# A graph network on one core: TensorE's adjacency loop taken one chunk at a time, and the node network laid out with nodes on partitions

### What does this kernel compute?

```python
def _L0_gnn_ref(x, edge_index, edge_attr, w1a, b1a, w1b, b1b, w2a, b2a, w2b, b2b):
    row, col = edge_index[0], edge_index[1]
    h = jnp.concatenate([x[row], edge_attr], axis=1)
    h = jnp.maximum(h @ w1a + b1a, 0.0)
    h = h @ w1b + b1b
    s = jax.ops.segment_sum(h, col, num_segments=x.shape[0])
    cnt = jax.ops.segment_sum(jnp.ones((col.shape[0],), x.dtype), col, num_segments=x.shape[0])
    agg = s / jnp.maximum(cnt, 1.0)[:, None]
    h2 = jnp.concatenate([x, agg], axis=1)
    h2 = jnp.maximum(h2 @ w2a + b2a, 0.0)
    return h2 @ w2b + b2b

def _L1_gnn_ref(feat, src, dst):          # K = 10, ALPHA = 0.1
    ...
    def step(f, _):
        f = f * src_norm[:, None]
        agg = jax.ops.segment_sum(f[src], dst, num_segments=n)
        f = agg * dst_norm[:, None]
        f = (1.0 - ALPHA) * f + ALPHA * feat0
        return (f, None)
    feat, _ = jax.lax.scan(step, feat, None, length=K)
    return feat

def _L2_gnn_ref(x, edge_index):
    return jax.ops.segment_sum(x[edge_index[0]], edge_index[1], num_segments=x.shape[0])

x = _layernorm(x + _L0_gnn_ref(...), axis=-1)
x = _layernorm(x + _L1_gnn_ref(x, src, dst), axis=-1)
x = _layernorm(x + _L2_gnn_ref(x, edge_index), axis=-1)
x = _layernorm(x + _L3_gnn_ref(...), axis=-1)
```

### Which lines change?

In the propagation stage PE's loop body becomes one chunk: each of the 11 passes is a loop of 14 rounds without a written-out first pair. The product buffer in PSUM and the turned buffer become single. A slot's matmuls are ordered by PSUM bank, and ACT copies the first bank when its matmuls of the chunk are over, the second at the end of the chunk. In the last pass the turn-back comes ahead of the first slot in every chunk, before in the first chunk alone. There are two packed buffers, as before. In the node network the product of the two weight matrices is made once, nodes lie on partitions in the middle, the chunks are written out without a loop, and chunk c's first products stand between the steps of chunk c-1.

```diff
--- before.py
+++ after.py
@@ -952,147 +952,170 @@
 def node_network(nc, k, s):
 
     sb, pb, sem, io = k.sb, k.pb, k.sem, k.io
-    w1b = sb("w1b", [M1, M1], F32, s)
-    count_row = sb("count_row", [M1, DH], F32, s)
-    w2x = sb("w2x", [D, DI], F32, s)
+    w1b = sb("w1b", [M1, DH], F32, s)
+    w1b_t = sb("w1b_turned", [DH, M1], F32, s)
...
         @block.tensor
         def _(pe):
             pe.wait_ge(weights_loaded, 16 * 7)
-            node_pe(pe)
+            nc.tensor.matmul(h_ps[0:DH, 0, 0:M1], w1b[:], k.ident[0:M1, 0:M1], start=True, stop=True).then_inc(w1b_turned, 1)
+            pe.wait_ge(w1b_copied, 1)
+            nc.tensor.matmul(g_ps[0:M1, 0:DI], w1b_t[:], w2g[:], start=True, stop=True).then_inc(both_made, 1)
+            pe.wait_ge(both_copied, 1)
+
+            def turn_and_sum(c):
+                if c > 0:
+                    pe.wait_ge(turned_copied, c)
+                for j in range(CB):
+                    mm = nc.tensor.transpose(place(x_ps, D, j), k.x[:, c * CB + j, :], k.ident[:])
+                mm.then_inc(turned, 1)
+                if c > 0:
+                    pe.wait_ge(before_ready, c)
+                for j in range(CB):
+                    at = (c * CB + j) * P
+                    mm = nc.tensor.matmul(g_ps[:, j * (DI + 1):(j + 1) * (DI + 1)], k.total[0:M1, at:at + P], both[:],
+                                          start=True, stop=True)
+                mm.then_inc(sums_ready, 1)
+
+            def own(c):
+                pe.wait_ge(turned_copied, c + 1)
+                for j in range(CB):
+                    mm = nc.tensor.matmul(xw_ps[:, j * DI:(j + 1) * DI], x_t[:, j * P:(j + 1) * P], w2x[:], start=True, stop=True)
+                mm.then_inc(xw_ready, 1)
+
+            def turn_hidden(c):
+                pe.wait_ge(h2_ready, c + 1)
+                for j in range(CB):
+                    mm = nc.tensor.matmul(place(h_ps, DI, j), h2[:, j, :], k.ident[:], start=True, stop=True)
+                mm.then_inc(h2_turned, 1)
+
+            def out(c):
+                pe.wait_ge(h2_copied, c + 1)
+                if c > 0:
+                    pe.wait_ge(taken, c)
+                for j in range(CB):
+                    mm = nc.tensor.matmul(o_ps[:, j * D:(j + 1) * D], h2_t[:, j * P:(j + 1) * P], w2b[:], start=True, stop=True)
+                mm.then_inc(out_ready, 1)
+
+            for c in range(NCH + 1):
+                if c < NCH:
+                    turn_and_sum(c)
+                if c > 0:
+                    turn_hidden(c - 1)
+                if c < NCH:
+                    own(c)
+                if c > 0:
+                    out(c - 1)
 
...
+
+            def copy_x(c):
+                act.wait_ge(turned, c + 1)
+                if c > 0:
+                    act.wait_ge(xw_ready, c)
+                for b, (at, n) in enumerate(HALVES):
+                    cp = nc.scalar.copy(x_t[0:D, at:at + n], x_ps[:, b, 0:n])
+                cp.then_inc(turned_copied, 1)
+
+            def relu(c):
+                act.wait_ge(before_ready, c + 1)
+                if c > 0:
+                    act.wait_ge(h2_turned, c)
+                nc.scalar.activation(h2[:], before[:], ACT.Relu).then_inc(h2_ready, 1)
+
+            def copy_hidden(c):
+                act.wait_ge(h2_turned, c + 1)
+                if c > 0:
+                    act.wait_ge(out_ready, c)
+                for b, (at, n) in enumerate(HALVES):
+                    cp = nc.scalar.copy(h2_t[0:DI, at:at + n], h_ps[0:DI, b, 0:n])
+                cp.then_inc(h2_copied, 1)
+
+            for c in range(NCH + 1):
+                if c > 0:
+                    relu(c - 1)
+                if c < NCH:
+                    copy_x(c)
+                if c > 0:
+                    copy_hidden(c - 1)
...
+
+            def means(c):
+                count = view(g_ps[:], DI, [[DI + 1, CB]])
+                dve.wait_ge(sums_ready, c + 1)
+                ts(inv[:], count, 1.0, None, ALU.max)
+                nc.vector.tensor_copy(view(k.small[:], c * (2 * CB), [[2, CB]]), count)
+                dve.drain()
+                nc.vector.reciprocal(inv[:], inv[:])
+                dve.drain()
+                if c > 0:
+                    dve.wait_ge(h2_ready, c)
+                tt(before[:], view(g_ps[:], 0, [[DI + 1, CB], [1, DI]]), view(inv[:], 0, [[1, CB], [0, DI]]), ALU.mult)
+                dve.drain()
+                dve.wait_ge(xw_ready, c + 1)
+                tt(before[:], before[:], view(xw_ps[:], 0, [[DI, CB], [1, DI]]), ALU.add).then_inc(before_ready, 1)
+
+            def take(c):
+                dve.wait_ge(out_ready, c + 1)
+                part = k.x[:, c * CB:(c + 1) * CB, :]
+                tt(part, part, view(o_ps[:], 0, [[D, CB], [1, D]]), ALU.add).then_inc(taken, 1)
+
+            for c in range(NCH + 1):
+                if c < NCH:
+                    means(c)
+                if c > 0:
+                    take(c - 1)
+            dve.drain()
 
 
 STRIPS = P // D
 HALVES = [(0, 4 * P), (4 * P, CW - 4 * P)]
-
-
-def node_programs(nc, k, total, w1b, count_row, w2x, w2g, b2a, w2b, s, banks):
...
 TURN_AFTER = 1
@@ -1115,21 +1138,21 @@
     tenth = sb("x_tenth", [P, NB, D], F32, s)
     norms = sb("norms", [P, NB, 2], F32, s)
     mean, var = sb("mean", [P, NB], F32, s), sb("var", [P, NB], F32, s)
-    turned = sb("turned", [P, 2, CW], F32, s)
+    turned = sb("turned", [P, CW], F32, s)
     select = sb("select", [P, D], F32, s)
     weight = sb("digit_weight", [P, DIGITS], F32, s)
     SLOTS = 2 * HG
     a_loaded = [sem(f"a_loaded{j}") for j in range(SLOTS)]
     a_unpacked, a_used = sem("a_unpacked"), sem("a_used")
     parts_ready = sem("parts_ready")
-    product_copied = sem("p_product_copied")
+    first_done, first_copied, second_copied = sem("p_first_done"), sem("p_first_copied"), sem("p_second_copied")
     summed, taken = sem("p_summed"), sem("p_taken")
     norm_in, norm_out = sem("ln_in"), sem("ln_out")
     x_ready, x_stored = sem("p_x_ready"), sem("p_x_stored")
...
             def each_chunk(eng, u, planes, body):
@@ -1173,79 +1196,82 @@
             @block.tensor
             def _(pe):
                 planes = pe.value_load(k.ctl[0:1, 1:2], min_val=1, max_val=DIGITS)
-                u = pe.alloc_register("pairs_pe")
-                pe.reg_mov(u, 0)
+                chunk = pe.alloc_register("chunks_pe")
+                pe.reg_mov(chunk, 0)
                 pe.sem_inc(a_used, HG)
                 pe.sem_inc(summed, 1)
-
-                def turn_back(n, m):
-
-                    pe.wait_ge(product_copied, n * 2 + (m + 2))
-                    pe.wait_ge(taken, n * 2 + (m + 1))
-                    was = 1 - m
+                CHUNKS = passes * DIGITS * NCH
+
+                def turn_back(t, was):
+
+                    pe.wait_ge(second_copied, t + 1)
+                    pe.wait_ge(taken, t + 1)
                     for j in range(CB):
-                        mm = nc.tensor.matmul(back[was][:, j * D:(j + 1) * D], turned[:, was, j * P:(j + 1) * P], select[:],
+                        mm = nc.tensor.matmul(view(back[:], was * 512 + j * D, [[1, D]]), turned[:, j * P:(j + 1) * P], select[:],
                                               start=True, stop=True)
                     mm.then_inc(summed, 1)
 
-                def product(n, m, source, p=None, turn_after=TURN_AFTER):
-
+                def product(p, source, turn_after):
+
+                    t = pe.snap(chunk, min_val=0, max_val=CHUNKS)
+                    was = pe.snap((t + 1) % 2, min_val=0, max_val=1)
                     if turn_after == 0:
-                        turn_back(n, m)
-                    pe.wait_ge(product_copied, n * 2 + (m + 1))
+                        turn_back(t, was)
                     for h in range(HG):
-                        if p is not None:
-                            await_alone(pe, k.passed_pe, parts_ready, p * HG + (h + 1))
-                        await_alone(pe, k.passed_pe, a_unpacked, n * SLOTS + (HG * m + h + 3))
-                        for j in range(HH):
-                            for r in range(3):
-                                for w in range(2):
+                        await_alone(pe, k.passed_pe, parts_ready, p * HG + (h + 1))
+                        await_alone(pe, k.passed_pe, a_unpacked, t * HG + (h + 3))
+                        for w in range(2):
+                            if h == 0:
+                                await_alone(pe, k.passed_pe, (first_copied, second_copied)[w], t + 1)
+                            for j in range(HH):
+                                for r in range(3):
 
                                     unit = (h * HH + j) * 3 + r
                                     strip = unit % 2 * 2 + (w + unit // 2) % 2
                                     rows = slice(strip * D, (strip + 1) * D)
-                                    mm = nc.tensor.matmul(view(prod[m][rows, w, :], 0, [[QW, 2], [1, QW]]),
```

(95 more changed lines are left out.)

### What did one profiled run look like?

One profiled execution on the slowest core, in us unless ns is written; L12 is line 12 of the kernel. 1 busy time (PEld: TensorE's weight loads), 2 busy tenths in 40 slices (PEclk: granted clock), 3 DMA queues, 4 the chain that ended last, 5 costly groups with the idle time before them and its releaser, 6 DMA issues. The chain is left out here.

```text
span 19690.5 us, 398678 instructions
## 1 busy us (share of the span) xinstructions
PE 14780.8 (75%) x139606; PEld 9708.7 (49%) x139607; DVE 10945.3 (56%) x15417; ACT 5227.7 (27%) x10549; POOL 7486.4 (38%) x8530
## 2 busy tenths in 40 slices
PE   3666666666666666699999999986778777777877
PEld 2555555555555554355555555554444444444444
DVE  6444444444444444455545555447777777777877
ACT  2333333333333332000000000003444444444443
POOL 4444444444444442000000000006667666666765
PEclk8666666666766666699999999998999999999998
DMA  2010000101000000155555555551111111111111
GB/s 72 20 23 21 22 22 21 23 20 23 21 22 22 21 22 20 59 175 174 176 174 176 173 177 173 173 167 32 28 27 28 27 28 27 27 26 27 28 27 27
DMA packets 1144188, 1253.94 MB, mean 64 GB/s; under 512 B 399196, under 2 KB 1111896, under 8 KB 1142456
## 3 DMA queue, kind: packets, MB, share of 16 engines
q1 hardware_dynamic: 932547, 1124.29, 19.1%
q0 software_dynamic: 210496, 113.01, 4.0%
HBM read 1143.04 MB, written 93.60 MB: 63 GB/s over the span
## 5 line engine op out<-in xcount | busy, mean ns | idle before, releaser
L1474 POOL DMA_INDIRECT m_src<-x_after_layer,m_idx x3240 | 3126.7, 965 | 6691.5 <-DMA m_idx<-in_src 5583.2
L180 POOL DMA_INDIRECT l_xin<-in_x,l_idx x3240 | 3091.1, 954 | 4444.7 <-DMA l_idx<-in_src 3284.2
L1207 PE MATMUL p_prod<-a_slot,f_parts 128*32 128x448 fp8e4 x90552 | 4468.0, 360 | 388.2 <-issue 276.8
L1207 PEld LDWEIGHTS p_prod<-a_slot,f_parts 128*32 128x32 bf16 x90552 | 2460.7, 99 | 2332.8 <-issue 571.7
L1605 PE MATMUL radial_ps<-radial_w,radial_hidden 128*128 128x384 f32 x6480 | 2623.4, 542 | 736.6 <-DVE m_products L1744 439.3
L581 PE MATMUL a_ps<-hot_hi,hot_lo 128*128 128x196 bf16 x6272 | 1644.0, 304 | 1904.5 <-ACT a_image L680 1019.7
L749 DVE TENSOR_TENSOR hot_hi<-window_hi,number_ps 128x1568 bf16<-128x1568 f32 x784 | 1401.0, 1787 | 2945.1 <-PE degree_ps L582 1546.9
L1610 PE MATMUL m_visit_ps<-m_products,m_onehot 128*128 128x288 f32 x8420 | 2456.8, 442 | 561.1 <-DVE m_onehot L1711 231.4
L1288 DVE TENSOR_SCALAR a_slot<-a_nibbles 128x1568 int32<-128x1568 int32 x1085 | 1059.3, 976 | 2377.4 <-PE p_prod L1207 1254.0
L1610 PEld LDWEIGHTS m_visit_ps<-m_products,m_onehot 128*128 128x128 f32 x8420 | 1677.2, 202 | 1372.3 <-issue 766.7
L1605 PEld LDWEIGHTS radial_ps<-radial_w,radial_hidden 128*128 128x128 f32 x6480 | 1227.6, 204 | 2020.9 <-issue 802.4
(11 more groups left out here) (202 smaller groups left out, 12638.3 us busy)
## 6 DMA issues: line engine op xcount, KB each, us to landing
a_nibbles<-multiplicity_digit SPq DMA_DIRECT2D x1085, 784.0 KB, 4.5
edge_w<-in_edge_weight SPq DMA_DIRECT2D x324, 320.0 KB
multiplicity_digit<-a_packed SPq DMA_DIRECT2D x392, 196.0 KB
l_xin<-in_x,l_idx POOLq DMA_INDIRECT x3240
m_src<-x_after_layer,m_idx POOLq DMA_INDIRECT x3240
xt<-in_edge_attr SPq DMA_DIRECT2D x324, 80.0 KB
edge_directions<-rel_unit SPq DMA_DIRECT2D x12, 675.0 KB
m_unit<-edge_directions SPq DMA_DIRECT2D x324, 25.0 KB
```

What stands on the lines that cost most here:

```text
L180: pool.indirect_dma_start(k.xin[m][:, j, :], None, k.io["x"], bass.IndirectOffsetOnAxis(k.idx[m][:, j:j + 1], 0)).then_inc(k.gathered[m], 16)
L1207: mm = nc.tensor.matmul(view(prod[m][rows, w, :], 0, [[QW, 2], [1, QW]]), source[:, h * HH + j, r * D:(r + 1) * D], slots[h][:, 2 * w:2 * ...
L1474: pool.indirect_dma_start(src[m][:, j, :], None, k.x3_d, bass.IndirectOffsetOnAxis(idx[m][:, j:j + 1], 0)).then_inc(gathered[m], 16)
```

### What were the times without the change?

| quantity | value |
|---|---|
| time, median of 3 runs | 19634.68 us (19603.71 to 19659.94) |
| profiled execution: its time, its span | 19692.28 us, 19690.5 us |
| mean granted TensorE clock of the profiled execution | 0.832 |
| busy: PE | 14780.8 us (75%) |
| busy: DVE | 10945.3 us (56%) |
| busy: POOL | 7486.4 us (38%) |
| busy: ACT | 5227.7 us (27%) |
| adjacency matmuls (L1207), 90552 | 4468.0 us busy, 388.2 us idle just before them |

### What was predicted before the run?

The prediction took PE as the bound in propagation and, after the change, in the node network. It summed 19635 + 510 for extra jumps - 200 for the node network to about 19940 us, between 19500 and 20220.

### What happened to the run time?

Run time went down by 3.3%.

The kernel after takes 18997.37 us in the median of 8 runs (18972.05 to 19048.62), against 19638.81 us (19603.71 to 19677.43) for the kernel before: ratio 0.9674, 95% interval 0.9660 to 0.9689, so 3.3% faster. The profiled executions took 18975.31 and 19692.28 us.

What follows compares the result with a forecast made beforehand.

Steps and rivals of the forecast that it cites:

- the stops of about 4 and 2 us: Propagation stage, turn of the loop over pairs: PE stands still 4.08 us, then 2.21 us, from jumping back, not late data.
- the same price per jump: New propagation loop: 13 jumps a pass, eight more in each of 11 passes at 5.8 us, adding about 510 us.
- its rival: Propagation loop: jump cost depends on body length and the halved body pays none, about 19115 us; chance of faster 0.21.
- The price of a jump before: Old propagation loop: of 34 us excess a pass, all but some 5 given to five jumps, about 5.8 us each.
- the time per chunk: Propagation stage before: 73088 matmuls in 4000 us make 32.2 us a chunk, 450 us a pass, against 416 undisturbed.
- the turn of a pass: Propagation stage before: some 5 of the 34 us in excess a pass were given to it.
- The node network: Node network stage: 405 us before, about 216 us after, saving about 190 to 200 us.
- The bound named for it: Node network after: PE bounds it, about 14.4 us a round over 15 rounds.
- the bank order and the single buffers: Propagation stage: they move little, as the matmul rate is unchanged and the copies lie beside PE's work.
- such a wait: Last pass of propagation: the wait of the earlier turn-back was said to lie inside the gap at the jump.

### Why was the prediction wrong?

**The main cause.** The kernel became 641 us faster. The body of the loop that feeds the adjacency matmuls had been too long for TensorE to keep: its instructions were loaded anew at each round, and each jump back stopped the engine. Halved to one chunk, the body is kept and the jump costs nothing that the trace shows. The propagation stage fell from 5057.9 to 4644.6 us. Putting two chunks back into the body, and nothing else, cost 350 us in the median, 407 us in the stage, and brought the instruction queue from 1.36 back to 14.61 MB. The new node network took 247 us less, which was forecast in kind.

**The stops were read rightly.** The prediction said that the stops of about 4 and 2 us where the loop turned came from jumping back in a long program, not from late data. They returned with the two-chunk body while buffers, bank order and data were those of the kernel after.

**The step that failed** was the next one: that the new loop pays the same price per jump, at 13 jumps a pass instead of 5, for 510 us more. It pays nothing at these jumps, and the 413 us of the stage came off instead. The price hangs on whether the target of the jump is still held, and so on the body's length; it was taken as a constant of the jump. The body of one chunk jumps 13 times a pass and loads 1.36 MB in the whole kernel; the bodies of two and seven chunks load 14.61 and 13.06 MB. With seven chunks, which jumps least, (13.06 - 1.36) MB over 154 chunks make an estimated 76 KB of instructions a chunk, or 82 KB over 143 chunks if the 1.36 MB hold the body once for each of the 11 passes. So a body of about 80 KB was kept, one of about 160 KB was not; where between them the bound lies was not tried. The kernel after shows both sides in one trace: its inner jumps go back over one chunk and do not stop, the four of its outer loop go back over the code of two passes and stop PE for 3.56 to 3.94 us. The Trainium skill, in "Runtime: NRT & Kernel Launch", section "Instruction fetch mechanics", states 128 KiB of instruction memory for PE, refilled in blocks of 16 KiB, and that a taken branch whose target is not in the current window of two pages forces a fetch before execution goes on. These runs agree with the memory, the blocks and the stop: 14.53 MB in 887 packets are 16.4 KB each, and the two body lengths lie on either side of 128 KiB. They do not agree with a window of two blocks of 16 KiB, which would have reloaded the body of about 80 KB at each turn; the 1.36 MB measured decide against it here.

**What the profile of before already held.** The page listed 14.53 MB of instructions over 887 packets, and the prediction did not use that row. It was a hint that the long body was loaded anew at each round; and the node network's old loop, with 51 matmuls a round in the trace, turned with a PE stop of only 1.36 us, put down to ACT's copy. That pair of rows speaks for a price that depends on length. The prediction had this as its rival, at 19115 us, and gave 0.21 to a faster kernel.

**Two terms were mis-sized besides.** The price of a jump before was put at 5.8 us. For it the time per chunk was worked out by dividing all matmuls of a stretch by 588, the adjacency matmuls of a chunk, but the count holds the 14 turn-backs too; by 602 it is 32.95 us, 461 us a pass, not 32.2 and 450. That makes the excess some 45 us a pass and a jump some 8 us. The prediction's own reading of one turn, 68 us instead of 59.5, was 8.5. The 5 us that it set aside for the turn of a pass are no cost of every pass, as the kernel after stops only at every second one. The stage gave 413 us at 55 jumps, some 7.5 each, where the rival had put 319 in all. The node network was put at 405 us before and 216 after, a saving of 189 that the sum took as 200; it took 429 and 182, so 247 us came off. The bound named for it, PE's groups back to back, was right: 13.72 us a round measured at a granted clock of 0.50 (1.2 GHz), 14.4 forecast, and in some rounds less (10.5 us at 7855 us, where the granted clock was 0.67).

**How the gain divides.** With the new node network alone the kernel took 19302.09 us against 19618.29 beside it, 316 us less. By its profile 243 us of that are the node network's own and 56 lie in the unchanged adjacency stage (5002 us), where some stops were shorter. The new adjacency loop gives the rest of the way to 18997.37 us, some 305 us. That makes 621 of the 641; the other 20 are the difference between the two sets of runs of the kernel before (19618.29 and 19638.81 us).

**What was said to move little.** The prediction said that the bank order and the single buffers move little. That held only because the two were changed together. With the matmuls alternating between the two banks again, the single product buffer cost 194 us in the median, by 135 waits of up to 1.5 us for ACT's copy. In the last pass, where the turn-back comes first in each chunk, the trace of after shows such a wait of 0.97 us a chunk:

```profile
12504.66 1.74 PE L1210 MATMUL p_back<-select,turned 128*128 128x32 f32 x14 [0.97 <-ACT turned L1273]
```

The prediction hid it inside a stop at the jump; there is no such stop, and 15 of these waits cost 14.5 us.

### What carries over to other kernels?

Before pricing a loop's jump, read the instruction queue in the page: if its bytes grow with the rounds of the loop, the body is not kept, and the choice is a body short enough to be kept or so long that it hardly jumps (one chunk in the body 18997 us, seven 19026, which the runs do not tell apart, two 19348). A second buffer that costs a second copy of the code may be dearer than one buffer handed over in halves, if the halves finish at different times. Divide a count by what the count holds.

### What did the runs show of the hardware?

- A jump to a body that is not held cost 6 to 8 us here (66 jumps: 407 us; 11 jumps: 90 us), more than the stop of 3 to 6 us that the bracket names: most of the groups of 84 matmuls behind it took 5.4 to 7.1 us instead of 4.16.
- This slow start goes with TensorE's clock. With seven chunks in the body the granted clock was 1.00, 2.4 GHz, when PE came to stand still (10309.8 us), 0.50, 1.2 GHz, over the first matmuls behind the stop (10315 to 10319 us) and 1.00 again from 10321 us on. Over the group of 6.93 us it was 0.60, over groups of 5.72 and 5.44 us (two chunks) 0.72 and 0.76; 4.16 us divided by these shares gives 6.93, 5.78 and 5.47. Where the group took 4.16 us behind a stop of 3.00 us (the kernel before with the new node network) or 1.44 us (the banks mixed), the granted clock stayed at 1.00. In the kernel after, one stop of 3.56 us was followed by a group of 5.64 us and another of the same length by one of 4.16, so the length of the stop alone did not decide it; what did was not found. Over 3,000 us of the stage the granted clock was 0.96 in the kernel before and 1.00 after.
- Straight-line instructions that are loaded anew cost nothing visible: with seven chunks in the body each undisturbed chunk still ran at 27.99 + 1.75 us.
- The trace of the kernel before puts some of the stops at the jump down to DVE's unpacking, with the same length as others that it puts down to issue:

```profile
10852.04 0.37 PE L1207 MATMUL p_prod<-a_slot,f_parts 128*32 128x448 fp8e4 x4 [3.78 <-issue]
10920.13 0.37 PE L1207 MATMUL p_prod<-a_slot,f_parts 128*32 128x448 fp8e4 x4 [3.78 <-DVE a_slot L1289]
```

  With the body shortened this wait vanished at the loop's turns, with the code of DVE's unpacking unchanged. So the name in such a bracket did not tell the cause here.
